# Moving six of every 32 tiles of a GNN kernel's second edge scatter into a later stage, and summing border rows another way

**Profile.** The page is one execution under the profiler, slowest core; times in us unless marked ns, Lnnn a source line. Parts: engine busy times, 40 slices in busy tenths (PEclk is TensorE's granted clock), DMA queues, the critical chain, the costliest instruction groups (busy, mean ns, idle before and its releaser), DMA issues. The chain is left out here.

```text
span 8268.8 us, 147320 instructions
## 1 busy us (share of the span) xinstructions
PE 6115.0 (74%) x33956; PEld 4603.3 (56%) x33957; DVE 5197.6 (63%) x15296; ACT 3763.6 (46%) x11230; POOL 5178.9 (63%) x5160
## 2 busy tenths in 40 slices
PE   8766665666659999987898999799656556676675
PEld 7665564555546666654666666567334344444454
DVE  6787786666647777776888888721222223555556
ACT  3322222333336766762677777534000002777772
POOL 1577776777767777760666666410577774777772
PEclk9878777777779999998999999899777777788877
DMA  7511111111135555551666666511444443444442
GB/s 221 148 17 17 17 17 27 34 33 34 35 86 139 139 138 136 138 122 60 186 186 184 174 183 182 143 55 56 107 108 108 108 108 77 109 108 109 109 107 45
DMA packets 1026058, 850.07 MB, mean 103 GB/s; under 512 B 753591, under 2 KB 843109, under 8 KB 1025387
## 3 DMA queue, kind: packets, MB, share of 16 engines
q0 software_dynamic: 258592, 652.19, 28.9%
q1 hardware_dynamic: 721143, 147.68, 9.4%
q10 hardware_dynamic: 45780, 44.08, 1.6%
HBM read 722.89 MB, written 120.67 MB: 102 GB/s over the span
## 5 line engine op out<-in xcount | busy, mean ns | idle before, releaser
L1142 POOL DMA_INDIRECT edges_kv<-kv,edges_rec x1712 | 1849.8, 1080 | 817.4 <-issue 538.2
L1252 PE MATMUL banks<-edges_kv,edges_hot 128*128 128x288 f32 (+2 forms) x5136 | 1503.9, 441 | 330.6 <-DVE edges_kv L1526 283.4
L1252 PEld LDWEIGHTS banks<-edges_kv,edges_hot 128*128 128x128 f32 x5136 | 1028.0, 209 | 649.2 <-issue 336.8
L554 POOL DMA_INDIRECT by_src_records<-sort_by_src_rec,sort_pos_i x808 | 781.3, 967 | 476.9 <-DVE sort_pos_i L621 248.3
L1683 POOL DMA_INDIRECT edges_rows<-rel,edges_rec x856 | 810.8, 947 | 381.2 <-issue 254.4
L1142 POOL DMA_INDIRECT edges_kv<-feat,edges_rec x856 | 832.2, 972 | 272.9 <-issue 253.1
L1699 PE MATMUL banks<-edges_rows,edges_hot 128*128 128x256 f32 x1712 | 626.9, 530 | 464.5 <-DMA edges_rows<-rel,edges_rec 447.3
L554 POOL DMA_INDIRECT by_dst_records<-sort_by_dst_rec,sort_pos_i x808 | 781.3, 967 | 267.2 <-issue 231.7
L1699 PEld LDWEIGHTS banks<-edges_rows,edges_hot 128*128 128x128 f32 x1712 | 429.4, 263 | 662.1 <-issue 387.0
L1370 ACT ACTIVATE edges_off<-columns,edges_column 128x128 bf16<-128x128 f32 x2568 | 784.6, 390 | 0.0
L695 PE MATMUL banks<-sort_table,sort_hot_hi_t 128*128 128x128 f32 x3232 | 727.2, 363 | 56.6 <-DVE sort_junk L639 56.6
(11 more groups left out here) (436 smaller groups left out, 13398.7 us busy)
## 6 DMA issues: line engine op xcount, KB each, us to landing
edges_kv<-kv,edges_rec POOLq DMA_INDIRECT x1712
sort_feat<-in_edge_attr_dram SPq DMA_DIRECT2D x100, 256.0 KB, 3.4
rel<-tables_stage SPq DMA_DIRECT2D x100, 252.0 KB
by_dst_records<-by_dst_blank ACTq DMA_DIRECT2D x1, 17120.0 KB, 56.7
edges_rec<-by_dst_records SPq DMA_DIRECT2D x107, 160.0 KB
edges_rows<-rel,edges_rec POOLq DMA_INDIRECT x856
edges_kv<-feat,edges_rec POOLq DMA_INDIRECT x856
by_src_records<-sort_by_src_rec,sort_pos_i POOLq DMA_INDIRECT x808
```

Source lines behind the costliest of these rows:

```text
L554: pool.indirect_dma_start(O.rec, bass.IndirectOffsetOnAxis(ap=pos_i[:, b, c:c + 1], axis=0), rec[:, b, c, :], None).then_inc(scattered[b], 16)
L1142: pool.indirect_dma_start(kv[:, r, c, 0:koff + DIM], None, tab, bass.IndirectOffsetOnAxis(ap=reci[:, r, c, idx:idx + 1], axis=0)).then_inc ...
L1252: last = pe.matmul(ps[:, 6 + m % 2, 0:OW], hot[:, b % 2, c, :], kv[:, b % BUFS, c, koff:koff + OW], start=(c % 2 == 0), stop=(kind != 1 an ...
```

**Starting point.**

| | us |
|---|---|
| median of three runs | 8277.08 |
| profiled execution, its own time | 8270.65 |
| its span in the trace | 8268.8 |
| first scatter loop, GpSimd's first to last issue | 265.0 to 1291.4 |
| second scatter loop, GpSimd's first to last issue | 1313.5 to 2339.9 |
| words of continued rows, both orders, to the last copy | 2345.8 to 2365.3 |
| first joining | 3702 to 3934 |
| second joining, five stretches of 60 us from 5450: TensorE busy | 286.7 of 300 |
| last joining | 8139 to 8269 |

**Reference program.**

```python
h = relu(layernorm(x))
x = x + L0(h, ...)     # edge softmax per source node:      segment_max, exp, segment_sum, sum of v[t] * attn
x = x + L1(h, ...)     # edge softmax per destination node, then a dense block (256 -> 1024 -> 256)
x = x + L2(h, ...)     # out[dst] += (h @ weight[rel])[src], then a batch norm
x = x + L3(h, ...)     # edge softmax per destination node:  leaky_relu(el[src] + er[dst])
```

**Patch.**

- In the second scatter loop the last three of the four tile pairs of every fourth step (6 of 32 tiles, 150 of 808 in all) are not scattered. Their records go by a plain DMA into a table `late_rec`, their positions stay in the on-chip memory (`late_pos`), and the first joining loads and scatters them on GpSimd: 14 in its first part, 2 after each of seven border stores, the rest behind those.
- The joinings no longer use picks. A matrix `same` (28 tiles of 128 x 128) says which border rows belong to one node; 28 fp32 matmuls sum them, seven indirect DMAs on GpSimd write each sum to its node's row of a table `far` in memory, and 25 loads bring `far` back by blocks. Three such tables are filled with blanks at the end of the second scatter loop. `combine` is rewritten on the functions that the other two joinings use.
- What finds the continued rows is a stage of its own, called once for each order; for the records by destination it runs behind the first joining.
- In the first joining the stores of x and h move from GpSimd's queue to SyncE's.

```diff
+ROUND = 4
+LATE = 6
...
+            kept = PAIRS - O.late // 2
+            def is_late(b, d):
+                return bool(O.late) and b == ROUND - 1 and d >= kept
+            def landed(b):
+                return 16 * 2 * kept if O.late and b == ROUND - 1 else P
...
+                    def store_late(j):
+                        sp.wait_ge(words_ready, at(j, ROUND - 1)(1, 1))
...
+                        sp.dma_start(O.late_rec[bass.ds(j, 1)].rearrange("o p w -> p (o w)"),
+                                     rec[:, ROUND - 1, 2 * kept:G, :].rearrange("p c w -> p (c w)")).then_inc(late_stored, 16)
...
                         for d in range(PAIRS):
+                            if is_late(b, d):
+                                continue
                             pool.wait_ge(pos_ready, at(j, b)(PAIRS, d + 1))
...
             def scalar_end(act):
-                pass
+                for heads, far in C.far_tables:
...
+                    act.dma_start(far[0:FAR_ROWS].rearrange("(p c) w -> p c w", p=P),
+                                  C.far_blank[...].unsqueeze(1).to_broadcast([P, FAR_ROWS // P, DIM + 2 * heads])
+                                  ).then_inc(C.far_blanked, 16)
...
+def sum_parts(pe, C, L, S):
+    pe.wait_ge(S.same_ready, TB)
+    pe.wait_ge(S.conts_ready, 2)
+    for k in range(TB):
+        if k >= len(FAR_BANKS):
+            pe.wait_ge(S.sums_ready, k + 1 - len(FAR_BANKS))
+        for i in range(k + 1):
+            last = pe.matmul(C.psum[:, FAR_BANKS[k % len(FAR_BANKS)], 0:L.msg_width], S.same[:, same_column(k, i), :],
+                             S.conts[:, i, 0:L.msg_width], start=(i == 0), stop=(i == k))
+        last.then_inc(S.conts_summed, 1)
...
+def store_parts(pool, C, S, between=None):
+    pool.wait_ge(C.far_blanked, 16 * len(C.far_tables))
+    pool.wait_ge(S.node_step, 3)
+    for k in range(TB):
+        pool.wait_ge(S.sums_ready, k + 1)
+        pool.indirect_dma_start(S.far_dram, bass.IndirectOffsetOnAxis(ap=S.row_i[:, k:k + 1], axis=0), S.sums[:, k, :], None
+                                ).then_inc(S.far_out, 16)
+        if between:
+            between(k)
+def load_parts(sp, S):
+    sp.wait_ge(S.far_out, 16 * TB)
+    for g in range(GROUPS):
+        for b in members(g):
+            sp.dma_start(S.far[:, b, :], S.far_dram[b * BN:b * BN + P, :]).then_inc(S.far_in[g], 16)
...
-def sum_block(pe, C, L, S, b):
...
-    for k in range(TB):
-        for i in range(3):
-            last = pe.matmul(C.psum[:, b % 2, 0:L.out_width + 1], S.pick[:, b % PICKS, k, :], S.parts[:, i, k, :],
-                             start=(k == 0 and i == 0), stop=(k == TB - 1 and i == 2))
...
 def join_and_project(...):
+        placed = ROUNDS_IN * later.late
+        EARLY, BETWEEN = 14, 2
+        def place(pool, first, last):
+            for i in range(first, last):
+                r, c = i // later.late, i % later.late
+                pool.indirect_dma_start(later.rec, bass.IndirectOffsetOnAxis(ap=later.late_pos[:, r, c:c + 1], axis=0),
+                                        late_rows[:, r, c, :], None).then_inc(late_out, 16)
...
                     pool.tensor_scalar(weight[:, k, KV:KV + DIM], ..., q_scale, ALU.mult, ALU.mult).then_inc(weights_scaled, 1)
+                pool.wait_ge(late_in, 16)
+                place(pool, 0, EARLY)
...
-                for g in range(GROUPS):
-                    pool.wait_ge(x_added, 4 * g + 4)
-                    pool.dma_start(x_kept[:, group_of(g), :], x[:, group_of(g), :]).then_inc(x_stored, 16)
...
+                store_parts(pool, C, S, lambda k: place(pool, EARLY + BETWEEN * k, EARLY + BETWEEN * k + BETWEEN))
+                place(pool, EARLY + BETWEEN * TB, placed)
+                pool.wait_ge(late_out, 16 * placed)
...
 def build(nc, A, out):
                 sort_all(nc, C, A, x, by_src, by_dst, table("edge_projected", E, 32), kv0, q)
+                find_continued(nc, by_src, C)
...
+            join_and_project(nc, C, L, "tables1", far0, acc, x, kv1, ..., H1, by_dst)
+            find_continued(nc, by_dst, C)
...
-                combine(nc, C, L, "combine3", acc, x, True, result=(A["L3_gnn_bias"], out))
+                combine(nc, C, L, "combine3", far3, acc, x, A["L3_gnn_bias"], out)
```

More of the change, by code:

```diff
@@ L539, in body @@
                         beside.sync(sp, j, b, tail)
+                        if O.late and b == ROUND - 2 and not opening(j, b, ROUND):
+                            store_late(j - 1)
                     steps(sp, body)
+                    if O.late:
+                        store_late(ROUNDS - 1)
+                        sp.wait_ge(late_stored, ROUNDS * 16)
                     beside.sync_end(sp)
@@ L577, in record_words @@
                         cols = bass.ds(at(j, b)(G, 0), G)
-                        act.wait_ge(scattered[b], j * P)
+                        act.wait_ge(scattered[b], j * landed(b))
+                        if O.late and b == ROUND - 1:
+                            act.sem_inc(words_begun, 1)
+                            act.wait_ge(late_stored, j * 16)
                         act.sem_inc(words_begun, 1)
@@ L630, in body @@
                                 end = P * (c % 4) + P
-                                last = dve.scalar_tensor_tensor(out=junk[:, 0, c, 0:P + mates].rearrange("p (t e) -> p t e", e=P),
+                                last = dve.scalar_tensor_tensor(out=junk[:, c, 0:P + mates].rearrange("p (t e) -> p t e", e=P),
                                                                 in0=ps[:, 4 + h, end - P - mates:end].rearrange("p (t e) -> p t e", e=P),
@@ L896, in sort_all, with find_continued @@
                                         ("rel", rel_i, True), ("weight", weight, False)], SecondPass)
-        head_in = [ph.sem(f"head_in{i}") for i in range(2)]
+def find_continued(nc, O, C):
+    with phase(nc, f"{O.label}_continued") as ph:
+        prev, head = ph.sbuf("prev", [P, TB]), ph.sbuf("head", [P, TB])
+        cleared = ph.sem("cleared")
+        head_in = ph.sem("head_in")
         cont_step = ph.sem("cont_step")
@@ L901, in sort_all, with _ @@
         with ph.block() as block:
+            @block.gpsimd
+            def _(pool):
+                pool.memset(prev[:], 0.0).then_inc(cleared, 1)
+                pool.memset(head[:], 0.0).then_inc(cleared, 1)
             @block.sync
             def _(sp):
+                sp.wait_ge(cleared, 2)
                 with nc.allow_non_contiguous_dma(reason="one word per tile"):
[L905 to L908, removed]
-                            for k in range(TB):
[L910 to L913, removed]
+                    seg_word = O.rec[0:EP].rearrange("(t q) w -> q t w", q=P)[:, :, O.words["seg"]]
+                    for tile, q, lag in ((head, 0, 0), (prev, P - 1, 1)):
+                        for k in range(TB):
+                            first, last = max(k * P - lag, 0), min((k + 1) * P, T) - lag
+                            p0 = lag if k == 0 else 0
+                            sp.dma_start(tile[p0:p0 + last - first, k:k + 1],
+                                         seg_word[q, first:last].rearrange("(t o) -> t o", o=1)).then_inc(head_in, 16)
@@ L915, in _ @@
             @block.vector
             def _(dve):
[L917 to L925, removed]
+                dve.wait_ge(head_in, 16 * 2 * TB)
@@ L927, in _ @@
+                dve.tensor_tensor(prev[:], prev[:], head[:], ALU.is_equal).then_inc(cont_step, 1)
+                dve.wait_ge(cont_step, 1)
+                dve.tensor_tensor(O.cont_key[:], prev[:], head[:], ALU.mult).then_inc(cont_step, 1)
+                dve.wait_ge(cont_rows, 1)
+                dve.tensor_copy(O.cont_all[:, 0:512], C.psum[:, 0, :])
+                dve.tensor_copy(O.cont_all[:, 512:TB * P], C.psum[:, 1, 0:TB * P - 512])
             @block.tensor
             def _(pe):
[L929 to L934, removed]
+                pe.wait_ge(cont_step, 2)
@@ L937 @@
+                for k in range(TB):
+                    last = pe.matmul(C.psum[:, k // 4, P * (k % 4):P * (k % 4) + P],
+                                     O.cont_key[:, k:k + 1].to_broadcast([P, P]), C.ident[:], start=True, stop=True)
+                last.then_inc(cont_rows, 1)
 class Consts:
@@ L1960, with __init__ @@
-class Parts:
-    def __init__(self, ph, L):
-        H, CW = L.heads, L.out_width + 1
-        self.parts = ph.sbuf("parts", [P, 3, TB, CW], BF16)
-        self.pick = ph.sbuf("pick", [P, PICKS, TB, P], BF16)
-        self.far = ph.sbuf("far", [P, 2, GROUP, CW])
-        self.count = ph.sbuf("count", [P, 3, GROUP])
+class Parts:
+    def __init__(self, ph, L, far_dram):
+        H, OW = L.heads, L.out_width
+        self.far_dram = far_dram
+        self.conts = ph.sbuf("conts", [P, TB, OW])
+        self.same = ph.sbuf("same", [P, TRI, P])
+        self.sums = ph.sbuf("sums", [P, TB, OW])
+        self.dump_i = ph.sbuf("dump_i", [P, TB], I32)
+        self.dump = ph.sbuf("dump", [P, TB])
```

(125 more changed lines are left out.)

436 lines of the change are left out of this document (110 added, 326 removed).

**Estimate beforehand.** The prediction took GpSimd's scatters, 1.27 us a tile, to pace the second scatter loop, and GpSimd to become the first joining's limit. Its terms, -175 - 25 - 18 + 20 = -198 us, gave 8080 us, range 8020 to 8160.

**After the run.** The edit saved 2.6% of the run time.

| | before | after |
|---|---|---|
| median, eight runs each | 8280.11 us (8269.91 to 8292.82) | 8066.27 us (8057.54 to 8080.16) |
| ratio, 95% interval | | 0.9743 [0.9733, 0.9754] |
| profiled execution, its own time | 8270.65 us | 8067.72 us |
| span in the trace | 8268.8 us | 8066.0 us |

A forecast was written before the change was run, and what follows sets the result against it.

The forecast's parts named there:

- The loop: Second scatter loop: taking out 150 of 808 tiles at 1.27 us gives 191 us, counted as 175 us gained.
- the discount of 16 us: Second scatter loop: relief comes only once in four steps, so 175 us was counted instead of 191.
- The way to the other side: Second loop held by TensorE, ScalarE, VectorE, falls only 40 us; placements add 155 us: about 8370 us; chance of slower 0.05.
- The first joining: Stage from 3702 to about 3934: GpSimd becomes the limit with the returned tiles, and the stage gains nothing.
- the queue's length: First joining: GpSimd's 14 placements, seven stores and 136 more, 157 x 1.27 = 199 us from 3732 to about 3934.
- The second joining: Bound by TensorE; later groups' matmuls leave, the border sums' round trip through memory comes in: 25 us gained.
- the last: Last joining: border matmuls of 26.8 and 13.8 us and picks give way to about 20 us: 18 us gained.
- The second stage for continued rows: An added second stage that finds continued rows, claimed to cost about 15 us.
- The filling of the tables: Three tables of 3.5 MB filled beside the end of the loop, claimed to cost about 5 us.
- The forecast's sum of -198: Whole kernel: -175 for the loop, -25 and -18 for two joinings, +20 for added costs, giving 8080 us.

The follow-up runs named there:

- late tiles alone: Kernel before, picks kept, plus 150 tiles moved from the second loop to GpSimd in the first joining, x and h stored from SyncE: 8113.56 us, ratio 0.9799.
- border sums alone: Changed kernel with no late tiles: all 808 tiles scattered in the second loop, border sums and split continued-rows stage kept: 8216.18 us, ratio 0.9928.

**Why the prediction was right, and which terms were off.**

The forecast was 8080 us, with a range of 8020 to 8160; measured were 8066.27 us, against 8280.11 before. The mechanism was right; sizes in it were off. **The main cause of the outcome: the second scatter loop is paced by GpSimd's indirect DMAs at 1.27 us a tile, and taking 150 of its 808 tiles out shortened it from 1026.4 to 836.7 us.** With those tiles put back and the rest of the change kept, the loop took 1027.5 us and the kernel 8216.18; with the late tiles alone it took 836.1 us and the kernel 8113.56.

1. *The loop, forecast at -175 us: -189.7.* The count, 150 x 1.27 = 191 us, was right. The mis-sized term is the discount of 16 us "because the relief comes unevenly", once in four steps. GpSimd never stopped for it: in 820 us of the loop it waited 29.0 us for positions over 645 tiles, never longer than the usual gap of 0.3 us, and ScalarE's wait for landed scatters fell from 291.5 us to 0.8. The other engines were no longer held. TensorE even needed less time for the same matmuls, 580 us where it took 635 with the late tiles put back, at a granted clock of 0.89 instead of 0.78. The way to the other side, that the chain of TensorE, VectorE and ScalarE holds the loop and it falls by 40 us only, did not come about; but VectorE is now busy 691 of 830 us, so not many more tiles can leave before it does (an estimate from these two: (830 - 691) / 1.27 is room for some 110 tiles at most, were VectorE never to wait).

2. *The first joining, forecast to gain nothing: +10.7 us.* That GpSimd becomes its limit was right: with the seven border stores put ahead of all placements, the other engines ended 30 us sooner, counted from the stage's start, and the stage did not get shorter (247.7 us against 243.8; the kernel took 8072.7 us against 8066.27, the intervals overlapping). The mis-sized term is the queue's length. The forecast was 157 x 1.27 = 199 us; from the first placement to the end of the last it took 214.7 us. Of the 15 us more, 7.9 are placements slower than the loop's 0.969 us (153.2 us for 150), 4.4 a wait for a border sum (4.7 us where the usual gap is 0.3), and 2.8 one gap of 3.1 us between two placements. The queue began 25 us into the stage, 5 us sooner than the forecast had it, so some 10 us were left. The placements nevertheless cost the stage only 243.8 - 210.2 = 33.6 us of about 191 us of GpSimd work, since without them the border sums would have made it 210.2 us long. This is where the change is not the sum of its parts: border sums alone are worth 61.9 us, late tiles alone 164.5, together 213.8, so 12.6 us less than the 226.4 of both. Each alone also pays some 14 us for the second stage for continued rows, which the full change pays once, so the loss is nearer 26 us (an estimate from these stage lengths), of which 22 lie in the first joining.

3. *A loss that the forecast did not have: TensorE's clock.* The forecast let the border matmuls leave the first joining and did not speak of the clock. Before, stretches of 25 to 30 us of that stage ran at a granted clock of 0.85 to 1.00; with the picks (the one-hot border matmuls) gone the same stage ran at 0.73 to 0.78, a good part of the time at the lower of the two levels, 1.2 instead of 2.4 GHz, and the records of the projection matmuls took 789 ns on average instead of 682. A group of five blocks still became shorter, some 31 us instead of 33 to 36, but less than it could. With border sums alone and matmuls of zeros added, the clock was 1.00, a group took 26.0 us instead of 30.5, and the stage 197.6 us instead of 210.2. The Trainium skill, page "TensorE: Matmul & The Clock Gate", section "What's actually happening", says that the slow clock is the default and activity releases it. These traces agree (1.00 with the added matmuls, 0.78 without). In the full change GpSimd ends the stage, so this gain would not have reached the end; no run put the matmuls of zeros into the full change.

4. *The other terms.* The second joining was forecast at -25 us and gave -27.5, the last at -18 and gave -23.6; both come with the border sums alone as well (503.9 and 105.7 us) and not with the late tiles alone. The second stage for continued rows was put at 15 us and cost 14.8. The filling of the tables was put at 5 us at the end of the second loop; it happens at the end of the first, and no cost of it shows: that loop is 1.6 us longer than before, but its 808 DMAs take 0.969 instead of 0.967 us each, which makes 1.6 us.

5. *What stays open.* Layer 1 is 10.0 us longer after the change, with no change in its code. With border sums alone it was 2.6 us longer than before, with late tiles alone 1.8, with both 10.0, and 8.7 with the border stores first. Edge layers with unchanged code also differ by some us from kernel to kernel (layer 3 from 1128.9 to 1138.8), and no run isolates this one. The forecast's sum of -198 came close to the 202.8 us between the two spans (213.8 between the medians) partly by luck, because such terms cancel: the loop gave 15 us more than said, the joinings at the end 8 more, and layer 1 and the first joining took 21 back.

**What to carry to other kernels.**

Where one engine issues back to back and the others are seen waiting for its results, work taken out of its queue is worth its full pace per item, as long as the others' own busy time stays below the new length; the uneven relief, once in four steps, cost nothing here, where the records have buffers for a round of four steps. Put the work back into a stage where that engine idles, but first count the queue there: the stage then ends with the longer of the two chains, and what another part of the change saves on the shorter one is lost. When matmuls are removed from a stage that waits on other engines, look at the granted clock of that stretch as well as at the busy time.

**What the runs showed of the hardware.**

- Indirect DMAs issued by GpSimd were slower beside VectorE operations that read two operands on chip. The timeline of after (start us, us, engine, line, operation):

```profile
3713.52 1.48 DVE L1969 TENSOR_TENSOR acc<-acc,tables_dens 128x1280 f32<-128x1280 f32 x1
3714.12 1.72 POOL L2167 DMA_INDIRECT by_dst_records<-tables_late_rows,by_dst_late_pos  x1 [0.30 <-issue]
3714.92 1.48 DVE L1970 TENSOR_TENSOR tables_far<-tables_far,tables_dens 128x1280 f32<-128x1280 f32 x1
3716.14 1.10 POOL L2167 DMA_INDIRECT by_dst_records<-tables_late_rows,by_dst_late_pos  x1 [0.31 <-issue]
3716.43 1.49 DVE L1972 TENSOR_TENSOR acc<-acc,tables_far 128x1280 f32<-128x1280 f32 x1
3717.55 1.22 POOL L2167 DMA_INDIRECT by_dst_records<-tables_late_rows,by_dst_late_pos  x1 [0.30 <-issue]
```

  Three placements beside three such operations took 1.72, 1.10 and 1.22 us, where the median is 0.968. Of the 150 placements of after, all 25 that took more than 1.00 us overlap such an operation; together they are 8.1 us above the median. Over the stage the mean was 1.021 us, and 1.055 in the kernel with late tiles alone. That they overlap is seen; that the one slows the other was not tested by a run. The Trainium skill, page "SBUF — State Buffer", section "Who interferes with whom", says that a VectorE instruction with two SBUF inputs contends with a GpSimd instruction that reads SBUF. The rows fit that, as the offsets of these DMAs lie in SBUF, the on-chip memory. The same section of the Trainium skill reports that a probe showed `tensor_tensor` not stalling DMA, and infers the reason. The rows are a case in which indirect DMAs beside `tensor_tensor` took longer.
- The same second loop ran at a granted clock of 0.78 over 1020 us when GpSimd held it back, and of 0.89 over 830 us with fewer issues: TensorE held back by another engine was granted less, and its matmuls took 635 us instead of 580.
